# Cross-attention's keys and values made at other places of the turn, biases as a matmul of a row of ones, Silu in one ScalarE pass

**Profile.** How to read it: one execution, slowest core, us unless ns; L and a number is a source line. 1 busy time by engine, 2 the same in 40 slices (tenths; PEclk the granted TensorE clock), 3 DMA queues, 4 the chain that set the end, 5 groups by cost and what they waited for, 6 DMA issues and landing times.

```text
span 4600.1 us, 52574 instructions
## 1 busy us (share of the span) xinstructions
PE 3150.2 (68%) x18384; PEld 2193.3 (48%) x18400; DVE 2459.4 (53%) x5367; ACT 1339.5 (29%) x2211; POOL 601.0 (13%) x982
## 2 busy tenths in 40 slices
PE   5258667585775858677585866758577585867758
PEld 5236445353544535454363644535355453545435
DVE  0265564646546464555746556464654646455573
ACT  0222323323233232223322232332323323322332
POOL 0010211102011120201101021110201111020110
PEclk9668778796877878788796877878787787878879
DMA  5200000000000000000000000000000000000000
GB/s 155 67 13 1 18 1 18 1 1 18 1 18 1 13 6 1 18 1 18 1 4 14 1 18 1 18 0 1 18 1 18 1 13 6 1 18 1 6 1 6
DMA packets 62681, 59.21 MB, mean 13 GB/s; under 512 B 16178, under 2 KB 58834, under 8 KB 62323
## 3 DMA queue, kind: packets, MB, share of 16 engines
q1 hardware_dynamic: 60148, 46.17, 3.4%
q0 software_dynamic: 2176, 8.39, 0.6%
HBM read 41.95 MB, written 12.59 MB: 12 GB/s over the span
## 4 chain that ended last, share of the span: by engine, by line
issue 56%; PE 16%; DVE 14%; POOL 8%; ACT 1%; POOLq 0%; DVEq 0%; DMA 0%; SPq 0%
PE PS L967 6%; POOL rstd L719 3%; DVE arena L1538 3%; POOL arena L756 2%; POOL XB L723 2%; PE PS L1060 2%; PE PS L1172 2%; PE PS L1145 1%; PE PS L1008 1%; DVE arena L1535 1%; DVE arena L1565 1%; DVE arena L1549 1%; DVE arena L1545 1%; PE PS L961 1%; PE PS L1173 1%
## 5 line engine op out<-in xcount | busy, mean ns | idle before, releaser
L719 POOL TENSOR_TENSOR rstd<-rstd,mhalf 128x2 f32<-128x2 f32 x224 | 170.8, 762 | 2536.9 <-DVE rstd L1359 2536.9
L945 ACT ACTIVATE arena<-PS 128x1024 f32<-128x1024 f32 x256 | 253.4, 1022 | 464.5 <-PE PS L1276 464.5
L1619 DVE TENSOR_REDUCE MX<-PS 128x8 f32<-128x2048 f32 x128 | 283.6, 2285 | 138.4 <-PE PS L1252 138.4
L1276 PE MATMUL PS<-arena,KX 32*128 32x256 f32 x2048 | 269.2, 393 | 15.8 <-ACT arena L945 15.8
L967 PE MATMUL PS<-xT,inW 128*128 128x256 f32 x1024 | 251.4, 411 | 0.0
L1425 DVE SCALAR_TENSOR_TENSOR arena<-PS,arena 128x384 f32<-128x384 f32 x256 | 130.8, 553 | 218.1 <-PE PS L1060 217.9
L967 PEld LDWEIGHTS PS<-xT,inW 128*128 128x128 f32 x1024 | 214.6, 212 | 33.7
L1252 PE MATMUL PS<-KX,arena 32*128 32x256 f32 x2048 | 171.6, 456 | 82.9 <-DVE MX L1619 81.6
L1276 PEld LDWEIGHTS PS<-arena,KX 32*128 32x128 f32 x2048 | 180.1, 184 | 94.9 <-ACT arena L945 44.5
L807 ACT ACTIVATE xT<-PS 128x512 f32<-128x512 f32 x160 | 94.0, 598 | 399.4 <-PE PS L961 399.4
L1060 PE MATMUL PS<-xT,cT 32*128 32x256 f32 (+1 forms) x1024 | 169.3, 465 | 45.4 <-DVE arena L1425 45.4
(11 more groups left out here) (262 smaller groups left out, 6897.6 us busy)
## 6 DMA issues: line engine op xcount, KB each, us to landing
xall<-in_x POOLq DMA_DIRECT2D x8, 1024.0 KB, 6.7
xin<-in_x SPq DMA_DIRECT2D x32, 256.0 KB
cin<-in_ctx SPq DMA_DIRECT2D x32, 256.0 KB, 2.8
out_dram<-Y SPq DMA_DIRECT2D x32, 256.0 KB, 2.2
keys_d<-keysS SPq DMA_DIRECT2D x1, 2048.0 KB
vals_d<-valsT SPq DMA_DIRECT2D x32, 64.0 KB
keys<-keys_d SPq DMA_DIRECT2D x32, 64.0 KB
vals<-vals_d SPq DMA_DIRECT2D x32, 64.0 KB
```

The costliest lines, as they stand in the source:

```text
L719: G.tensor_tensor(rstd[s][:], rstd[s][:], mhalf[:, 0:TB], ALU.pow).then_inc(ln_rstd, 1)
L945: A.activation(PT[s][p % PTN].rearrange("p u t n -> p (u t n)"), bank(s, 2, 2), ACT.Exp, scale=XD ** -0.5).then_inc(pt_made, 1)
L1276: last = T.matmul(bank(s, 2 + v)[:, sb_ * S:(sb_ + 1) * S], KX[s][rows(j), c, toks(sb_)], QX[s][rows(j), c, :], start=True, stop=True)
L1619: V.tensor_reduce(MX[s][:, :, XJ * c:XJ * (c + 1), MAXROW].rearrange("p t j -> p j t"), bank(s, 0, 4).rearrange("p (j t n) -> p j t n", j= ...
```

**Starting point.**

| what | value |
|---|---|
| time, median of 3 (lowest to highest) | 4611.39 us (4601.36 to 4612.04) |
| profiled execution: its time, its span | 4601.84 us, 4600.1 us |
| busy: PE, DVE, ACT, POOL | 68%, 53%, 29%, 13% of the span |
| mean granted TensorE clock | 0.798 of full speed |
| one turn, from one Mamba output norm to the next (chain of waits) | 272.9 us (2048.47 to 2321.39) |
| in 2035 to 2052 us: PE busy, clock | 15.99 of 17.00 us, 1.00 |
| in 2052 to 2125 us (cross-attention): PE busy, clock | 63.43 of 73.00 us, 0.98 |
| in 2125 to 2157 us (last block, first attention): PE busy, clock | 18.54 of 32.00 us, 0.68 |
| in 2214 to 2250 us (feed-forward): PE busy, clock | 16.04 of 36.00 us, 0.75 |

**Task.**

```python
x = _layernorm(x + _L0_attn_ref(x, ...))                     # attention on 4 pooled keys, ends in out @ Wo + bo
x = _layernorm(x + _L0_xattn_ref(x, ctx_1024, ctx_1024, ...))   # mLSTM
x = _layernorm(x + _L0_ffn_ref(x, ...))                      # gate = silu(x @ w_gate.T); (gate * up) @ w_down.T
x = _layernorm(x + _L1_attn_ref(x, ...))                     # Mamba
x = _layernorm(x + _L1_xattn_ref(x, ctx_1024, mask, ...))    # cross-attention
x = _layernorm(x + _L1_ffn_ref(x, weight))                   # x @ sign(weight).T

# in _L1_attn_ref
xb, z = split(normed @ in_w + in_b)
xa = silu(conv(xb) + conv_b)
gated = ssm_out * silu(z)
return gated @ out_w + out_b
# in _L1_xattn_ref
kv = (context @ Wkv + bkv)
...
return out @ Wp + bp
```

**Change tried.** Keys of sequence 0 are made after the first attention's scores, keys of sequence 1 after the mLSTM's last transposes, and values after the last Silu of the feed-forward block. A bias is put into PSUM by a matmul of a row of ones with the bias row, and the product is added to it. ScalarE's Silu takes the place of Tanh and the passes around it. GpSimd's bias additions, and the buffer XB, are gone.

```diff
 # GpSimd
-                def add_bias(s, src, bias):
-                    for tb in range(TB):
-                        last = G.tensor_tensor(XB[s][:, tb, :], src[s][:, tb, :], bias[:], ADD)
-                    last.then_inc(x_added, 1)
...
 # ScalarE
+                def keep_keys(s, banks):
+                    for u, k in enumerate(banks):
+                        nth(act, k_made, i, 2 * SLOTS, 2 * s + u + 1)
+                        A.activation(KX[s][:, 2 * u:2 * u + 2, :].rearrange("p c n -> p (c n)"), bank(s, k), ACT.Copy)\
+                         .then_inc(k_kept, 1)
+                keep_keys(0, (0, 2))
...
+                A.preload_act_table_set("silu_and_others")
...
-                    A.activation(TH[s], bank(s, 0, 2), ACT.Tanh, scale=small[s][:, 2, tb:tb + 1]).then_inc(th_made, 1)
+                    A.activation(TH[s], bank(s, 0, 2), ACT.Silu, scale=small[s][:, 2, tb:tb + 1]).then_inc(th_made, 1)
...
+                for s in PAIR:
+                    once(act, v_made, i, s)
+                    A.activation(VX[s][:, :, :, 0:XD], bank(s, 0).rearrange("p (t h d) -> p t h d", t=TB, d=XD),
+                                 ACT.Copy).then_inc(vx_made, 1)
                 for s in PAIR:
                     once(act, p2_scaled, i, s)
...
                 for s in PAIR:
+                    once(act, z_made, i, s)
+                    for c in range(CB):
+                        last = A.activation(ZG[s][:, c, :], bank(s, 0, 2)[:, c * S:(c + 1) * S], ACT.Silu,
+                                            bias=inb[:, CB + c:CB + c + 1])
+                    last.then_inc(z_kept, 1)
                     once(act, xc_made, i, s)
-                    A.activation(XA[s], XC[s], ACT.Tanh).then_inc(xc_tanh, 1)
-                    once(act, z_half, i, s)
-                    A.activation(YC[s][0], ZG[s], ACT.Tanh).then_inc(z_tanh, 1)
+                    A.activation(XA[s], XC[s], ACT.Silu).then_inc(xa_made, 1)
...
 # TensorE
+                def biased(dst, k):
+                    T.matmul(dst.rearrange("p (t n) -> p t n", t=TB), onesrow[:],
+                             brow[:, k, :].unsqueeze(1).broadcast_to([1, TB, D]), start=True, stop=False)
+                def keys_of(s, banks):
+                    once(pe, mask_put, i, s)
+                    for c in range(XC4):
+                        dst = bank(s, banks[c // 2])[:, c % 2 * S:(c % 2 + 1) * S]
+                        for k in range(KC):
+                            T.matmul(dst, packed(k, 1)[:, c * P:(c + 1) * P], cT[s][:, k, :], start=(k == 0), stop=False)
+                        last = T.matmul(dst, kmat[:].rearrange("k h r -> k (h r)")[:, c * P:(c + 1) * P], krow[s][:],
+                                        start=False, stop=True)
+                        if c % 2:
+                            last.then_inc(k_made, 1)
...
                     last.then_inc(sc_made, 1)
+                once(pe, c_kept, i, 0)
+                keys_of(0, (0, 2))
...
                     last.then_inc(att_turned, 1)
+                    biased(bank(s, 3), 0)
...
                 turn_values(SLOTS - 1)
+                keys_of(1, (2, 3))
...
                         gate_up(tb, s)
+                for s in PAIR:
+                    nth(pe, th_made, i, TB * SLOTS, SLOTS * (TB - 1) + s + 1)
+                    biased(bank(s, 0), 3)
+                    for sb_ in range(TB):
+                        for k in range(KC):
+                            last = T.matmul(bank(s, 0)[:, sb_ * D:(sb_ + 1) * D], cT[s][:, k, toks(sb_)], Wv[:, k, :],
+                                            start=False, stop=(sb_ == TB - 1 and k == KC - 1))
+                    last.then_inc(v_made, 1)
...
                         last.then_inc(yf_made, 1)
+                    for s in PAIR:
+                        biased(bank(s, 0), 1)
...
                     last.then_inc(mo_made, 1)
-                for s in PAIR:
-                    once(pe, mask_put, i, s)
-                    for c in range(XC4):
-                        dst = bank(s, 0, 2)[:, c * S:(c + 1) * S]
-                        for k in range(KC):
-                            T.matmul(dst, packed(s, k, 1)[:, c * P:(c + 1) * P], cT[s][:, k, :], start=(k == 0), stop=False)
-                        last = T.matmul(dst, kmat[:].rearrange("k h r -> k (h r)")[:, c * P:(c + 1) * P], krow[s][:],
-                                        start=False, stop=True)
-                        if c % 2:
-                            last.then_inc(k_made, 1)
-                    for sb_ in range(TB):
-                        last = product(bank(s, 3)[:, sb_ * D:(sb_ + 1) * D], lambda k: cT[s][:, k, toks(sb_)],
-                                       lambda k: Wv[:, k, :], KC)
-                    last.then_inc(v_made, 1)
...
                     weighted(s, XC4 - 1)
+                    biased(bank(s, 3), 2)
...
 # VectorE
-                        link(V.scalar_tensor_tensor(TH[s], TH[s], 1.0, bank(s, 0, 2), ADD, MUL))
                         V.tensor_tensor(P2[s][:, tb, :], TH[s], bank(s, 2, 2), MUL).then_inc(gu_used, 1)
...
                     last.then_inc(xc_made, 1)
-                    once(dve, z_made, i, s)
-                    for c in range(CB):
-                        last = V.tensor_scalar(ZG[s][:, c, :], bank(s, 0, 2)[:, c * S:(c + 1) * S],
-                                               inb[:, CB + c:CB + c + 1], 0.5, ADD, MUL)
-                    last.then_inc(z_half, 1)
-                    once(dve, xc_tanh, i, s)
-                    V.scalar_tensor_tensor(XA[s], XA[s], 1.0, XC[s], ADD, MUL).then_inc(xa_made, 1)
-                for s in PAIR:
-                    once(dve, z_tanh, i, s)
-                    link(V.scalar_tensor_tensor(ZG[s], YC[s][0], 1.0, ZG[s], ADD, MUL))
...
-                    residual(s, bank(s, 2), XB, 4)
+                    residual(s, bank(s, 0), X, 4)
```

More of the change, by code:

```diff
@@ L47 @@
 ARENA = 9504
-K_DVE = 197
+K_DVE = 189
 def constants():
@@ L130, in build @@
         ones8 = sb("ones8", [MH, S])
[L131 to L134, removed]
+        brow = sb("brow", [1, 4, D])
         hw_b = sb("hw_b", [P, D])
@@ L276, in _ @@
                 load(rep[:], a["c_rep"])
[L277 to L280, removed]
+                load(hw_b[:], row("L0_xattn_out_w"))
+                for k, (n, lo) in enumerate((("L0_attn_bo", 0), ("L1_attn_out_b", 0), ("L1_xattn_bp", 0), ("L1_xattn_bkv", D))):
+                    load(brow[:, k, :], a[n][lo:lo + D].rearrange("(a n) -> a n", a=1))
                 load(gw[0:MH, :], a["L0_xattn_igate_w"])
@@ L695, in _ @@
                     settled(sp)
-                    nth(sp, x_added, i, 3 * SLOTS, s + 1)
+                    nth(sp, ln_var, i, LNS * SLOTS, s + 1)
                     settled(sp)
@@ L714, in _ @@
         def _(g):
+            g.wait_ge(zeros_set, SLOTS)
             with g.Fori(0, TURNS) as i:
@@ L734, in _ @@
                     G.tensor_scalar(krow[s][0:1], mrow[s][0:1], -NEG, NEG, MUL, ADD).then_inc(mask_put, 1)
+                for s in PAIR:
+                    pow_half(s, 0)
                 for s in PAIR:
@@ L768, in _ @@
                     pow_half(s, 3)
-                for s in PAIR:
-                    once(g, x3_ready, i, s)
-                    add_bias(s, X, ob_b)
                 with g.If(branch(g, i)):
@@ L783, in _ @@
                     pow_half(s, 4)
-                for s in PAIR:
-                    once(g, x4_ready, i, s)
-                    add_bias(s, X, bp_b)
                 for s in PAIR:
@@ L853, in _, with silu_of @@
                                  ACT.Square).then_inc(hsq_made, 1)
-                def tanh_of(tb, s):
+                keep_keys(1, (2, 3))
+                def silu_of(tb, s):
                     nth(act, gu_made, i, TB * SLOTS, SLOTS * tb + s + 1)
-                    A.activation(TH[s], bank(s, 0, 2), ACT.Tanh, scale=small[s][:, 2, tb:tb + 1]).then_inc(th_made, 1)
+                    A.activation(TH[s], bank(s, 0, 2), ACT.Silu, scale=small[s][:, 2, tb:tb + 1]).then_inc(th_made, 1)
                 for s in PAIR:
@@ L923, in _ @@
                     skipped(act, (ss_kept, SLOTS))
[L925 to L929, removed]
                 for s in PAIR:
@@ L990, in _ @@
                     for tb in range(TB):
-                        last = T.transpose(bank(s, 2)[0:HC, toks(tb)], SC[s][:, tb].rearrange("p h c -> p (h c)"), ident[:])
+                        last = T.transpose(bank(s, 1)[0:HC, toks(tb)], SC[s][:, tb].rearrange("p h c -> p (h c)"), ident[:])
                     last.then_inc(att_turned, 1)
+                    biased(bank(s, 3), 0)
                 for s in PAIR:
@@ L996, in _ @@
                         last = T.matmul(bank(s, 3)[:, tb * D:(tb + 1) * D], AT[s][0:HC, toks(tb)], vals[s][:],
[L997 removed]
+                                        start=False, stop=(tb == TB - 1))
                     last.then_inc(att_out, 1)
@@ L1001, in _ @@
                     once(pe, x1_ready, i, s)
```

(58 more changed lines are left out.)

27 lines of the change are left out of this document (9 added, 18 removed).

**Predicted.** No engine bounds the whole 272.9 us turn; each stage has its own last wait, TensorE where keys and values are made. 10.5 + 3.5 + 6 + 2 - 2.5 = 19.5 us a turn, times 16 about 312 us: 4300 us, range 4225 to 4395.

**Outcome.** Change in run time: +0.78%.

The changed kernel takes 4645.41 us (median of 11 runs, 4615.79 to 4665.62) against 4603.64 us before (median of 11, 4600.40 to 4612.04). The ratio, which goes by the means, is 1.0078, with a 95% interval of 1.0056 to 1.0099: the change made the kernel a little slower, where 4300 us had been forecast. The runs of the changed kernel also lie further apart, 50 us against 12 us. The profiled execution took 4629.90 us.

The account below looks back on a forecast made before the run.

Parts of the forecast that it names:

- ones-row matmuls: In Mamba's output and cross-attention's end: bias matmuls estimated at 0.85 us each, adding 2.5 us a turn on the path.
- the price of the clock: Cross-attention's first projections: TensorE idles some 3 us before the transposes, its clock may fall; 3 us a turn taken off.
- cross-attention's gain: Before cross-attention: moving keys and values away frees about 13.5 us a turn, entered in the sum as 10.5 us.
- The keys fit in the idle stretches: First attention and feed-forward: keys of 6.6 us mostly fit idle of 6.2 and 8.3 us; the first costs under 1 us.
- The feed-forward block: Feed-forward: Silu removes four VectorE passes of 1.22 us, 3.5 us of them on the path.
- Mamba: Mamba: Silu removes VectorE passes ahead of the second sequence's small product; 4.3 us, up to 8, taken as 6 us.
- The norm passes: Norm passes beside GpSimd's additions: shrink from 1.56 us to about 0.75 us, winning 2 us a turn.
- A way to slower: Moved work at half clock: 29 us lost against 25 won, 4675 us; slower by over 0.3% had chance 0.03.
- five losses: Within the slower case: keys overrun gaps by 7 and 5 us, values 5, projections 7, biases 5.

**Why the prediction was wrong.**

The forecast was 4300 us (4225 to 4395), faster with a chance of 0.95. Measured were 4645 us, 0.8% slower than before.

**The main cause.** TensorE's granted clock takes the gain back. In a usual turn of the changed kernel, cross-attention takes 82.0 us at a mean clock of 0.77. In two of its sixteen turns the same instructions took 68.1 us at 0.95. In its first attention the keys of sequence 0 took 12.6 us at half clock in 11 of 15 turns, and 6.7 us at full clock in three. With useless full-size matmuls put into cross-attention's idle, and the keys' mask matmuls padded with zeros from 2 to 128 rows, the changed kernel took 4366.6 us, 5.2% less than before, though it does more work. Silu and the ones-row matmuls are not needed for the loss: the kernel before with keys and values alone moved took 4667.4 us, with the clock at 0.50 for 27 to 41 us on end in the cross-attention of every turn.

**The step that failed** was the price of the clock, in two terms of the sum. The prediction took 3 us a turn off cross-attention's gain, for a clock that may fall for its first projections, and nothing for a later fall. And it priced the keys of sequence 0 at full clock, so that moving them into the first attention would cost nothing. In the mean over the turns cross-attention took 80.7 us where the forecast had 68.6 (79.1 less 10.5), and the first attention 27.6 where it had 19.0. That is 20.7 us a turn, and the whole distance between the forecast (19.5 us won) and the outcome (1.4 us lost) is 20.9.

**Cross-attention.** Its loss was 13.9 us in a usual turn (82.0 against 68.1), and not in the projections: the clock fell there, and once more in the scores, and each time was back within 4 us. It fell a third time 5 us into the shifted scores (the products made again once the maxima are known), behind a turning of the score maxima in which TensorE had waited 2 us for VectorE, and then stayed at 0.50 for 30 us of gapless matmuls, nearly all of 32 rows or of 32 outputs. The kernel before runs the same matmuls in the same order. What it had, and the change took away, was a timing of the turn at which no fall met that place: its turns all took 78.7 to 79.8 us there. That this timing was chance rather than merit is suggested by the changed kernel with keys and values put back to their old place: 83 us in 12 turns, and 97 us in 4 of 16.

**"The keys fit in the idle stretches."** They were priced at 6.6 us, from a row at full clock, for an idle stretch of 6.2 us in which the clock of the kernel before had fallen to 0.50. At half clock they took 12.6 us. With the two bias matmuls behind them, 2.1 us each at half clock, the first attention took about 29 us in a usual turn and 27.6 us in the mean instead of 19.0. With the mask matmuls padded it took 20.9 us, and 18.9 us with the useless matmuls in cross-attention too. For the other sequence's keys, after the mLSTM, the step was right: they ran at full clock and left 1.75 us of the gap.

**The ones-row matmuls** were put at 0.85 us each and 2.5 us a turn in all; they took about 1.0 us at full clock. The two in the first attention were not in the sum. With keys and values at their old place that stage took 21.5 us against 19.0, so they are worth some 2.5 us there, an estimate from these two numbers.

**What was right.** The gain is there when the clock is. The shortest turn of the changed kernel took 257.0 us, 16 us less than before, and with the mask matmuls padded 254.5 us, 18.5 less; 19.5 had been forecast. In the two turns with a cross-attention of 68.1 us its scores began 12.8 us earlier than before, the bias matmuls near its end gave 2 us back, and it came down by 11.0 us (79.1 to 68.1), forecast 10.5 for the move. The feed-forward block won 3.0 us (forecast 3.5) and Mamba 5.9 us, about the forecast. The norm passes fell from 1.56 to 0.74 us once GpSimd's additions were gone.

**The chances.** A way to slower was named, half clock for the moved work and 4675 us, 30 us from the measured time, and given a chance of 0.03. That the number came so near is luck: of its five losses (both sequences' keys, the values, the projections, the biases) the first came as described (12.6 us of keys in a gap of 6.2) and the biases in part, the second sequence's keys ran at full clock, and the 13.9 us of cross-attention are not among them. Yet the time table of before had a clock of 0.68 and 0.75 in the very stages to which the work was moved, and the full clock in the stage from which it was taken.

**What stays open.** Why a fall comes at one moment and not at another was not settled, nor what in a stream of matmuls brings the clock back. Nor was it tried what makes the changed kernel's times spread over 50 us; that falls land differently in each execution was only argued.

**What to carry to other kernels.**

Price moved matmuls at the clock of the stretch into which they go, and price what they leave behind at the clock that the stretch will have without them. Where a stage of few-row or few-column matmuls follows a wait, look at the granted clock in windows of 1 us in several turns: if the same stage takes two different times, the shorter one tells what the clock is worth. Padding thin matmuls to 128 rows, or putting full-size matmuls into the idle ahead of such a stage, is then a cheap test and may be the better kernel (here 4366.6 us with both), but where the clock mostly holds, such filler only costs (4658.6 against 4604.2 us in the kernel before). And look at all stages after such a test: the filler in cross-attention alone gave 183 us, and a third of that came from the first attention, where the falls of the clock had moved behind the keys.

**What the runs showed of the hardware.**

- A fully busy TensorE can stay at half clock: 30 us at 0.50 in the cross-attention of the changed kernel (2114 to 2144 us of its profile), with matmuls of 32 rows by 256 columns and of 128 rows by 32 outputs. The Trainium skill, page "TensorE: Matmul & The Clock Gate", section "What's actually happening", says that the default state is throttled and activity releases it, and puts this down to how busy TensorE has been recently. The runs agree that what TensorE did before decides; but busy time as the profile counts it is not that activity, and here the measurement decides.
- Few rows alone do not keep the clock down: in the scores, also matmuls of 32 rows, it was back within 4 us of its fall, in the same turn.
- The same thin matmuls keep a full clock once they have it: the clock was 0.98 in cross-attention with the useless full-size matmuls put into its idle, all of which lie ahead of or among the first four shifted products.
- Padding with rows that compute nothing brought the clock back. With 4 of 12 matmul calls of the keys padded with zero weights from 2 to 128 rows, each of 11 falls ahead of the keys ended within 7 us; without, 22 falls ahead of them or early in them lasted 24 to 31 us.
- Among matmuls of 128 rows one of 2 rows is not cheaper but dearer: at full clock the keys take 6.7 us with 2-row mask matmuls and 5.3 us with padded ones, and two mask matmuls 0.69 against 0.59 us. The same page of the Trainium skill, section "Why this matters for your kernels", has it that a single 32-row matmul takes the time of one with 128 rows. The runs agree that few rows save nothing; that they cost something, here with 2 rows, goes beyond the page.
- A matmul of a row of ones by 512 columns in f32 is no small thing: about 1.0 us at full clock and 2.1 us at half.
